# Edge messages spread over the columns one list column at a time, by compare and multiply with a scalar per partition

**Profiler page.** How to read it: one execution, slowest core, us unless ns; L and a number is a source line. 1 busy time by engine, 2 the same in 40 slices (tenths; PEclk the granted TensorE clock), 3 DMA queues, 4 the chain that set the end, 5 groups by cost and what they waited for, 6 DMA issues and landing times.

```text
span 1228.5 us, 16166 instructions
## 1 busy us (share of the span) xinstructions
PE 732.0 (60%) x4919; PEld 431.5 (35%) x4919; DVE 909.5 (74%) x1779; ACT 424.7 (35%) x780; POOL 374.2 (30%) x391
## 2 busy tenths in 40 slices
PE   0333589889443470048999887500122289999992
PEld 0133123223132140036666655300021256666661
DVE  3988888888768668979999888696898934444444
ACT  1413344444222221242666544012122034444440
POOL 4100300000200001027777777200000067777751
PEclk9755799999655675557999998855655589999996
DMA  8000000000000000011222221085001011111112
GB/s 209 1 0 1 1 1 1 1 1 1 0 1 0 1 1 32 4 29 28 64 75 62 61 45 18 5 267 130 0 0 35 1 22 25 26 25 26 26 22 109
DMA packets 25402, 41.61 MB, mean 34 GB/s; under 512 B 10219, under 2 KB 14443, under 8 KB 24299
## 3 DMA queue, kind: packets, MB, share of 16 engines
q1 hardware_dynamic: 12395, 29.12, 8.3%
q0 software_dynamic: 10624, 7.30, 4.2%
q10 hardware_dynamic: 2304, 4.20, 0.9%
HBM read 31.17 MB, written 9.42 MB: 33 GB/s over the span
## 4 chain that ended last, share of the span: by engine, by line
DVE 37%; PE 26%; POOL 16%; issue 14%; ACT 3%; DMA 3%; DVEq 1%; POOLq 0%; SPq 0%; ACTq 0%; PEldq 0%
POOL hS L2195 15%; PE ps L1778 9%; PE ps L1790 5%; DVE dn L729 3%; DVE seg L731 2%; DVE hS L776 2%; PE ps L1799 2%; DVE ACC L1406 2%; DVE lnvar L626 2%; DVE XC L623 2%; DVE lnsum L620 1%; DMA keys<-in_up 1%; PE ps L1959 1%; DVE hS L998 1%; PE ps L1871 1%
## 5 line engine op out<-in xcount | busy, mean ns | idle before, releaser
L2195 POOL DMA_INDIRECT hS<-src_rows,dn x176 | 181.3, 1030 | 58.7 <-issue 53.3
L2218 POOL DMA_INDIRECT hS<-x_rows,fetch x78 | 75.8, 972 | 230.0 <-DVE fetch L864 206.6
L1778 PE MATMUL ps<-xt,arena 128*128 128x256 f16 x936 | 129.9, 279 | 0.9 <-ACT xt L1514 0.7
L2042 PE MATMUL ps<-arena 128*128 128x320 f32 x352 | 109.7, 469 | 27.5 <-DVE arena L1250 27.5
L920 DVE SCALAR_TENSOR_TENSOR hS<-ps,sil 128x512 f32<-128x512 f32 x117 | 77.2, 685 | 59.6 <-ACT sil L1520 59.6
L1520 ACT ACTIVATE sil<-ps 128x512 f32<-128x512 f32 x117 | 69.9, 597 | 120.8 <-PE ps L1778 120.8
L1483 ACT ACTIVATE hS<-ps,ub 128x512 f32<-128x512 f32 x128 | 80.2, 683 | 55.0 <-PE ps L1831 54.9
L1778 PEld LDWEIGHTS ps<-xt,arena 128*128 x936 | 87.0, 98 | 32.9 <-issue 17.7
L2225 POOL DMA_INDIRECT y_rows<-hS,fetch x78 | 77.0, 988 | 47.3 <-DVE hS L927 35.1
L2042 PEld LDWEIGHTS ps<-arena 128*128 128x128 f32 x352 | 70.5, 205 | 59.1 <-issue 34.3
L1668 PE MATMUL ps<-identh,yg 128*128 128x128 f16 x160 | 22.5, 291 | 108.2 <-DVE yg L669 92.2
(11 more groups left out here) (438 smaller groups left out, 1527.7 us busy)
## 6 DMA issues: line engine op xcount, KB each, us to landing
arena<-place_rows SPq DMA_DIRECT2D x22, 256.0 KB, 3.4
unit_out<-sil ACTq DMA_DIRECT2D x16, 256.0 KB
hS<-src_rows,dn POOLq DMA_INDIRECT x176, 2.9
ACC<-in_up SPq DMA_DIRECT2D x6, 457.5 KB, 6.3
keys<-in_up SPq DMA_DIRECT2D x6, 457.5 KB, 8.3
hS<-unit_out SPq DMA_DIRECT2D x1, 2048.0 KB, 13.1
dn<-in_dn SPq DMA_DIRECT2D x1, 1536.0 KB, 21.6
hS<-x_rows,fetch POOLq DMA_INDIRECT x78, 2.4
```

The costliest lines, as they stand in the source:

```text
L1778: ins = t.matmul(ps[2 * w + n % 2][:, c * SLOT:(c + 1) * SLOT], up3[:, part, bass.ds(expert[0] * PER_E + (w * UP3H + at), P)], xt3[:, i % ...
L2042: ins = t.matmul(ps[6 + b % BANDS][:, 0:BAND * MSG], onehot[:, b % 2, c], spread[:, b % 2, c].rearrange("p w m -> p (w m)"), start=False, ...
L2195: q.indirect_dma_start(gsrc[:, b % GATHERS, c], None, src_rows, bass.IndirectOffsetOnAxis(ap=nodes[:, at:at + 1].bitcast(U32), axis=0)).th ...
L2218: q.indirect_dma_start(got3[:, i % AHEAD, j], None, x_rows, bass.IndirectOffsetOnAxis(ap=fetch[:, 0, at:at + 1].bitcast(U32), axis=0)).the ...
```

**Timings so far.**

- median of 3 runs: 1234.06 us
- the profiled execution's own time: 1230.44 us
- span of its profile: 1228.5 us
- VectorE (DVE) busy: 909.5 us (74%)
- TensorE (PE) busy: 732.0 us (60%)
- ScalarE (ACT) busy: 424.7 us (35%)
- GpSimd (POOL) busy: 374.2 us (30%)
- first and last message product of the 22 blocks start at: 567.6 and 780.0 us
- the spread, L1250: 44 instructions, 63.8 us
- the matmuls that add the blocks, L2042: 352 instructions, 109.7 us
- the gathers, L2195: 176 instructions, 181.3 us

**Reference program.**

```python
h = (x_flat @ W_gat).reshape(M, HEADS, NUM_EXPERTS)
src = jnp.concatenate([edge_index[0], loops])
dst = jnp.concatenate([edge_index[1], loops])
e = jax.nn.leaky_relu(a_src[src] + a_dst[dst], negative_slope=0.2)
...
alpha = ee / (denom[dst] + 1e-16)
msg = h[src] * alpha[:, :, None]
agg = jax.ops.segment_sum(msg, dst, num_segments=M)
```

**Change tried.** The column's one-hot `hot_w` is no longer read by the spread. Eight instructions, one per list column, compare the column number with the edge's place (a scalar per partition) and multiply by the message in one pass; they replace two instructions of four list columns each. Each raises the semaphore, and TensorE waits for each column by itself. `hot_w` is still made, since the choice of the target's values uses it.

```diff
                 if b:
-                    v.wait_ge(spread_made, 2 * b)
+                    v.wait_ge(spread_made, BLK * b)
                 st(v.tensor_tensor(hot_w, bc(iotaW[:, 0:BAND].unsqueeze(1), [P, BLK, BAND]),
...
-                for h in range(2):
-                    shape = [P, 4, BAND, MSG]
-                    v.tensor_tensor(spread[:, half, 4 * h:4 * h + 4], bc(hot_w[:, 4 * h:4 * h + 4].unsqueeze(3), shape),
-                                    bc(m[:, 4 * h:4 * h + 4].unsqueeze(2), shape), ALU.mult).then_inc(spread_made, 1)
+                for c in range(BLK):
+                    at = b * BLK + c
+                    v.scalar_tensor_tensor(spread[:, half, c], bc(iotaW[:, 0:BAND].unsqueeze(2), [P, BAND, MSG]),
+                                           place_t[:, at:at + 1], bc(m[:, c:c + 1], [P, BAND, MSG]), ALU.is_equal, ALU.mult).then_inc(spread_made, 1)
...
-            v.wait_ge(spread_made, 2 * BLOCKS)
+            v.wait_ge(spread_made, BLK * BLOCKS)
...
             def add_block(b):
                 t.wait_ge(hot_made, b + 1)
                 for c in range(BLK):
-                    if c % 4 == 0:
-                        t.wait_ge(spread_made, 2 * b + c // 4 + 1)
+                    t.wait_ge(spread_made, BLK * b + c + 1)
```

**Predicted.** VectorE was taken to pace the edge stage at first, the gathers in later blocks; 21 longer blocks put the last message product about 9 us later, TensorE starts about 1 us earlier, net 8 us slower: 1242 us, between 1234 and 1248.

**Outcome.** The kernel now needs 2.6% more time.

The changed kernel takes 1267.22 us (median of 6 runs, 1263.93 to 1269.12), the kernel before 1233.74 us beside it: the ratio is 1.0256, 95% interval 1.0231 to 1.0281. It is 33.5 us slower.

The account below looks back on a forecast made before the run.

Parts of the forecast that it names:

- Each column takes about 550 ns at a pitch of 0.47 us: Edge stage, VectorE's spread: eight scalar-per-partition instructions of 320 numbers take 3.8 us, so each block grows by about 0.95 us.
- TensorE starts the last eight columns about 1 us earlier: Last block's spread: its first column is ready after 0.55 instead of 1.49 us, so TensorE's last matmuls start earlier.
- The gathers, ahead of VectorE, no longer set the end: Edge stage: with VectorE's blocks longer, GpSimd's gathers get ahead; the last message product starts about 9 us later.
- the sum: Edge stage: 21 blocks at 10.55 us make 221.5 us against 212.4; with TensorE's earlier start, net 8 us slower.
- The other side: VectorE's spread: scalar fetch hides, pitch 0.41 us, block grows 0.46 us, 10 us vanish in gather waits; 1233 us.

**Why the prediction was wrong.**

The main cause of the measured 33.5 us: behind an unbroken row of compare-and-multiply instructions with a scalar per partition, one GpSimd gather per block is kept waiting through up to four of VectorE's histogram compares, until the row mask begins. In 21 of the 22 blocks such a gather took 2.56 to 3.69 us instead of 0.94, together 46.8 us more in the stage, which the gathers pace: a block's eight gathers, at a mean of 1.253 us with 0.30 us between two, take 12.4 us against 10.46 us of a VectorE block that doesn't wait for rows. With one wait added that breaks the row, and nothing else, the time fell to 1238.22 us, 1.0061 times the kernel before instead of 1.0256. By the ratios, which make the whole 31.5 us of 1232, about 24 us (0.0195) belong to the held gathers, and 7.5 us (0.0061) remain for VectorE's longer block and the added wait itself.

Point by point:

- *Each column takes about 550 ns at a pitch of 0.47 us, and a block of VectorE grows from 9.59 to 10.55 us.* Right: 546 ns, a pitch of 0.463 us (3.70 us for eight), and 10.46 us from one block's spread to the next where VectorE didn't wait (590.55 to 601.01). The 418 and 484 ns that this form took for 192 and 256 numbers elsewhere in the kernel were a good guide.
- *TensorE starts the last eight columns about 1 us earlier.* Right: from the start of the last message product to the end of the matmuls it took 9.99 us before (780.00 to 789.99) and 8.78 us after (820.50 to 829.28).
- *The gathers, ahead of VectorE, no longer set the end.* This step failed, and it carried the sum. It took over the gathers' pace from the kernel before, as if they went on by themselves while VectorE did something else. Their mean went from 1030 to 1253 ns, and they set the end more than before, with 32.8 us of VectorE's waits against 11.3. In the kernel with the added wait, where the mean is 1023 ns, the step holds: the message products lie 223.6 us apart where 221.5 were forecast, VectorE no longer waits for rows, and the kernel is 7 us slower than before where 8 were forecast. The block there is 10.65 us, the added wait included, so that the two come so close is in part luck.
- *The other side: the fetch of the scalar hides, and the time is 1233 us.* It doesn't hide: the same instruction with a constant takes 488 ns instead of 546. Those 58 ns were in the sum; the larger cost, that of the held gathers, was in neither.

A sign of it stood in the trace before, not of the long hold but of the gathers' dependence on VectorE: they took 0.94 us in the middle of a block, and those that met the first multiply of the spread up to 2.00 us, ending 0.9 us after that multiply gave way to the second. A group's mean of 1030 ns hides that; the timelines of both engines over one block show it.

The Trainium skill, "SBUF — State Buffer", section "Who interferes with whom", says that a VectorE instruction with two inputs in SBUF contends with a GpSimd instruction that reads SBUF. The trace agrees: gathers read their offsets from SBUF, and in the kernel before those that meet the spread's multiply of 1490 ns take up to 2.00 us instead of 0.94. By the Trainium skill's section "SBUF: two separate sides" on the same page, whichever of the two starts first gets the shared pair of ports for the whole instruction. Here the hold went on beyond the instruction: a gather of 3.49 us passed four boundaries, from the spread to the first compare and between the compares. From one compare to the next, waiting gathers got in in the kernel with eight plain multiplies and in the one with the break.

What the runs leave open is why the row doesn't let GpSimd in. They show this much. A waiting gather got in where the next instruction fetches a scalar per partition (from scalar column to scalar column, and at the row mask, which also reads only one tensor, so that there it may be that) and at a break. Behind four or more scalar columns, with no break, it didn't get in where a plain multiply or compare followed. In the last such block no row mask follows; there the gather was let in only as one more plain instruction, with a break behind it, ended (3.69 us). In rows without scalar columns, waiting gathers got in at plain boundaries: between compares, from the long multiply to the compares, between plain columns, and between columns with a constant.

One scalar column was not enough. With the eighth column alone made that way (1231.46 us), 21 gathers arrived during it and got in as the first compare began, 1.23 us each; two and three weren't tried. That it is the scalar, and not the compare and multiply as such, rests on the kernel with a constant, in which no gather arrived inside a compare: so far it is argued, not shown. How VectorE hands over was not seen.

**What to carry to other kernels.**

Before an instruction form on VectorE is changed beside GpSimd gathers, lay the timelines of both engines over one block and see at which boundaries the gathers get in: a forecast that carries the other engine's pace over unchanged can miss most of the cost. Where gathers set the end of a stage, one short wait in VectorE's row can be worth trying: here it delayed the compares by 0.13 us a block and gave back about 24 us. And when splitting an instruction is the aim, try the form it has first: eight plain multiplies with signals per column gave 1227.48 us, 0.9971 of the kernel before, where the scalar form gave 1.0256.

**What was not expected of the hardware.**

- A gather could be kept out for longer than any one VectorE instruction lasts: it took up to 3.90 us instead of 0.94, where the longest instruction in that row takes 0.69 us. That was with seven scalar columns and a plain eighth.
- A scalar per partition in place of a constant made a column of 320 numbers 58 ns longer (546 against 488 ns), and in a row of such instructions the boundary ahead of the next one let a waiting gather in, while the boundary ahead of a plain one behind them didn't.
- A break of 0.13 us in VectorE's row brought the longest gather from 3.69 to 1.46 us.
- With plain columns at a pitch of 0.41 us the gathers' mean fell below that of the kernel before (965 against 1030 ns) though VectorE's block was longer (10.16 against 9.59 us). Three pitches come close to the 1.25 us from one gather to the next; that this is why is not shown.
